# One power of eight columns on GpSimd, or two of four, each next to its variance

**Profiler page.** The page is one execution under the profiler, slowest core; times in us unless marked ns, Lnnn a source line. Parts: engine busy times, 40 slices in busy tenths (PEclk is TensorE's granted clock), DMA queues, the critical chain, the costliest instruction groups (busy, mean ns, idle before and its releaser), DMA issues.

```text
span 228.4 us, 4796 instructions
## 1 busy us (share of the span) xinstructions
PE 162.9 (71%) x1236; PEld 123.9 (54%) x1237; DVE 197.0 (86%) x693; ACT 170.1 (74%) x276; POOL 69.0 (30%) x141
## 2 busy tenths in 40 slices
PE   8769999999999999954433287777768101196672
PEld 7559999899999999943222121111121101195561
DVE  1666899999999999987678799999999998579983
ACT  3689989989999999762500379999999152499990
POOL 4067657734344444422000123334441000000000
PEclk9999999999999999995555589999999855559999
DMA  4862222222222000000000000000000000025574
GB/s 113 235 178 76 76 75 79 73 76 75 74 75 78 30 20 1 3 0 0 0 0 1 0 0 4 0 0 0 0 0 0 0 0 0 1 76 154 162 209 138
DMA packets 23982, 11.88 MB, mean 52 GB/s; under 512 B 1504, under 2 KB 23840, under 8 KB 23968
## 3 DMA queue, kind: packets, MB, share of 16 engines
q1 hardware_dynamic: 23968, 11.71, 17.6%
HBM read 7.52 MB, written 4.19 MB: 51 GB/s over the span
## 4 chain that ended last, share of the span: by engine, by line
DVE 39%; PE 37%; ACT 11%; issue 6%; DMA 1%; SPq 1%; POOL 1%; ACTq 1%; DVEq 0%; POOLq 0%
DVE top L1000 16%; DVE junk L735 6%; PE ps L1160 6%; PE ps L1141 5%; ACT u_all L624 5%; PE ps L1152 5%; ACT junk L624 5%; PE ps L1131 3%; PE ps L1126 3%; PE ps L1102 3%; PE ps L1117 2%; PE ps L1110 2%; DVE h L719 2%; DVE h L709 2%; PE ps L1095 2%
## 5 line engine op out<-in xcount | busy, mean ns | idle before, releaser
L1000 DVE MAX8 top<-ps 128x8 f16<-128x172 f32 (+1 forms) x180 | 43.9, 332 | 0.0
L600 ACT ACTIVATE h<-ps,deq 128x1024 f32 (+1 forms) x32 | 34.6, 1169 | 1.9 <-PE ps L1263 1.9
L404 POOL TENSOR_TENSOR h<-h,minus_half 128x8 f32<-128x8 f32 (+1 forms) x20 | 27.8, 1390 | 1.9 <-POOL h L391 0.3
L558 ACT ACTIVATE h<-x_sb,h 128x127 f32<-128x127 f32 (+1 forms) x64 | 26.3, 488 | 1.9 <-DVE h L677 1.8
L1285 PE MATMUL ps<-w12T,h2q 128*128 128x128 bf16 x256 | 19.2, 237 | 10.5 <-DVE h2q L1056 10.4
L667 DVE BATCH_NORM_STATS2 h<-x_sb 128x6 f32<-128x256 f32 (+1 forms) x64 | 23.0, 417 | 3.6 <-DMA x_sb<-in_x 3.6
L1256 PE MATMUL ps<-w12T,hq 128*128 128x512 bf16 x63 | 19.8, 395 | 8.7 <-DVE top L1000 5.0
L585 ACT ACTIVATE u_all<-h,round_up,s_quant 128x512 f32 (+1 forms) x15 | 12.6, 849 | 16.6 <-DVE s_quant L977 16.6
L1263 PE MATMUL ps<-hq,w12T 128*128 128x512 bf16 x64 | 19.9, 393 | 5.6 <-ACT h L600 5.3
L1285 PEld LDWEIGHTS ps<-w12T,h2q 128*128 128x128 bf16 x256 | 16.7, 107 | 13.0 <-DVE h2q L1056 6.3
L709 DVE TENSOR_SCALAR h<-x_sb,h 128x128 f32<-128x128 f32 (+1 forms) x64 | 18.9, 363 | 1.6 <-POOL h L404 1.6
(11 more groups left out here) (192 smaller groups left out, 378.2 us busy)
## 6 DMA issues: line engine op xcount, KB each, us to landing
x_sb<-in_x SPq DMA_DIRECT2D x16, 256.0 KB, 3.0
out_x<-x_sb SPq DMA_DIRECT2D x16, 256.0 KB, 2.3
h<-in_ctx SPq DMA_DIRECT2D x16, 154.0 KB
h<-in_L_ffn_w SPq DMA_DIRECT2D x2, 256.0 KB, 3.9
h<-in_L_xattn_Wk SPq DMA_DIRECT2D x1, 64.0 KB, 2.6
h<-in_L_xattn_Wv SPq DMA_DIRECT2D x1, 64.0 KB, 2.5
h<-in_L_xattn_Wq SPq DMA_DIRECT2D x1, 64.0 KB, 2.5
h<-in_L_xattn_bv SPq DMA_DIRECT2D x1, 64.0 KB, 3.4
```

Source lines behind the costliest of these rows:

```text
L404: pool.tensor_tensor(rstd[r][:, cols], var[r][:, cols], minus_half[:, cols], ALU.pow).then_inc(rstd_ready, 1)
L558: last = act.activation(x_hat[r][:, j * E:j * E + E - 1], group(x_sb, g, j, 1)[:, 0:E - 1], ACT.Identity, scale=rstd[r][:, j:j + 1], bias= ...
L600: act.activation(h2[:, bass.ds(c * (KB * GT) + k * (2 * GT), 2 * GT)], ps[:, 4 + 2 * k:6 + 2 * k, :].rearrange("p a b -> p (a b)"), ACT.Ge ...
L1000: last = dve.max(dst[:, at:at + TOP], ps[:, 2 * k:2 * k + 2, n:HID:SEG2])
```

**Starting point.**

| what | value |
|---|---|
| time, median of 3 | 230.61 us (230.33 to 230.79) |
| profiled execution: own time, span | 230.15 us, 228.4 us |
| busy: PE, DVE, ACT, POOL | 162.9, 197.0, 170.1, 69.0 us |
| chain that ended last | DVE 39%, PE 37%, ACT 11%, issue 6%, POOL 1% |

**Reference program.**

```python
def _layernorm(x, axis=-1, eps=1e-05):
    m = jnp.mean(x, axis=axis, keepdims=True)
    v = jnp.var(x, axis=axis, keepdims=True)
    return (x - m) / jnp.sqrt(v + eps)
...
    x = x + _L0_xattn_ref(_layernorm(x, axis=-1), ctx_1024, ctx_1024, mask_SxS2_bk1, ...)
    x = x + _L0_ffn_ref(_layernorm(x, axis=-1), L0_ffn_ln_g, L0_ffn_ln_b, L0_ffn_w1, L0_ffn_w2)
...
    def _L0_ffn_ref(x, ln_g, ln_b, w1, w2):
        h = _layernorm(x, ln_g, ln_b)
        h = _qlinear(h, w1)
        h = jax.nn.gelu(h, approximate=False)
        return _qlinear(h, w2)
```

**Change tried.** The power is split. The four variances of x are raised right behind their own variance instruction, and the four of h right behind theirs, one turn earlier in GpSimd's program than before (the turn in which the variance is made). Each has its own buffers and its own semaphore, and the consumers on DVE and ScalarE wait for that one. The copy of candidates (`keep_candidates`) moves ahead of the variance of h.

```diff
-        var, rstd = ring(P, 2 * G), ring(P, 2 * G)
+        x_var, x_rstd, h_var, h_rstd = ring(P, G), ring(P, G), ring(P, G), ring(P, G)
...
             def x_variance(g, r):
                 wait_apart(pool, x_stats, g + 1, pool_went_on)
-                pool.tensor_scalar(var[r][:, 0:G], x_stat[r][:, :, 2], 1.0, VAR_X, ALU.mult, ALU.add).then_inc(var_ready, 1)
+                pool.tensor_scalar(x_var[r], x_stat[r][:, :, 2], 1.0, VAR_X, ALU.mult, ALU.add).then_inc(x_var_ready, 1)
+
+            def x_scale(g, r):
+                wait(pool, xhat_ready, g - 1)
+                pool.wait_ge(x_var_ready, g + 1)
+                pool.tensor_tensor(x_rstd[r], x_var[r], minus_half[:, 0:G], ALU.pow).then_inc(x_rstd_ready, 1)
 
             def h_variance(g, r):
 
                 wait_apart(pool, h_stats, g + 1, pool_went_on)
-                pool.tensor_scalar(var[(r + H_NORM) % 2][:, G:2 * G], h_stat[r][:, :, 2], 1.0, VAR_H, ALU.mult, ALU.add).then_inc(var_ready, 1)
-
-            def scales_of(i, r):
-
-                wait(pool, xhat_ready, upto(i - 1))
-                wait(pool, hhat_ready, i - 1 - H_NORM)
-                pool.wait_ge(var_ready, upto(i + 1) + upto(i - ATTEND))
-                cols = slice(0 if runs(i) else G, 2 * G if runs(i - H_NORM) else G)
-                pool.tensor_tensor(rstd[r][:, cols], var[r][:, cols], minus_half[:, cols], ALU.pow).then_inc(rstd_ready, 1)
+                pool.tensor_scalar(h_var[r], h_stat[r][:, :, 2], 1.0, VAR_H, ALU.mult, ALU.add).then_inc(h_var_ready, 1)
+
+            def h_scale(g, r):
+                wait(pool, hhat_ready, g - 1)
+                pool.wait_ge(h_var_ready, g + 1)
+                pool.tensor_tensor(h_rstd[r], h_var[r], minus_half[:, 0:G], ALU.pow).then_inc(h_rstd_ready, 1)
...
             def phase_a(i, r):
                 if runs(i):
                     x_variance(i, r)
-                if runs(i) or runs(i - H_NORM):
-                    scales_of(i, r)
+                    x_scale(i, r)
...
+                if runs(i - LARGEST):
+                    keep_candidates(i - LARGEST, (r + LARGEST) % 2)
                 if runs(i - ATTEND):
                     h_variance(i - ATTEND, (r + ATTEND) % 2)
-                if runs(i - LARGEST):
-                    keep_candidates(i - LARGEST, (r + LARGEST) % 2)
+                    h_scale(i - ATTEND, (r + ATTEND) % 2)
...
             def negate_mean(g, r):
-                dve.wait_ge(rstd_ready, g + 1)
+                dve.wait_ge(x_rstd_ready, g + 1)
...
             def h_norm(g, r):
-                dve.wait_ge(rstd_ready, g + H_NORM + 1)
+                dve.wait_ge(h_rstd_ready, g + 1)
```

More of the change, by code:

```diff
@@ L241, in build @@
         bv_ready, g_ready, neg_mean_ready = sem("bv_ready"), sem("g_ready"), sem("neg_mean_ready")
-        x_stats, h_stats, var_ready, rstd_ready, xhat_ready, hhat_ready = (sem(n) for n in ("x_stats", "h_stats", "var_ready", "rstd_ready", "xhat_ready", "hhat_ready"))
+        x_stats, h_stats, x_var_ready, h_var_ready = (sem(n) for n in ("x_stats", "h_stats", "x_var_ready", "h_var_ready"))
+        x_rstd_ready, h_rstd_ready, xhat_ready, hhat_ready = (sem(n) for n in ("x_rstd_ready", "h_rstd_ready", "xhat_ready", "hhat_ready"))
         ctxT_full, ctxT_out, xT_full, xT_out = (sem(n) for n in ("ctxT_full", "ctxT_out", "xT_full", "xT_out"))
@@ L558, in x_norm @@
                     last = act.activation(x_hat[r][:, j * E:j * E + E - 1], group(x_sb, g, j, 1)[:, 0:E - 1], ACT.Identity,
-                                          scale=rstd[r][:, j:j + 1], bias=neg_mean[r][:, j:j + 1])
+                                          scale=x_rstd[r][:, j:j + 1], bias=neg_mean[r][:, j:j + 1])
                 last.then_inc(xhat_ready, 1)
@@ L674, in negate_mean @@
             def negate_mean(g, r):
-                dve.wait_ge(rstd_ready, g + 1)
+                dve.wait_ge(x_rstd_ready, g + 1)
                 wait(dve, xhat_ready, g - 1)
-                dve.scalar_tensor_tensor(neg_mean[r][:, :], x_stat[r][:, :, 1], -1.0, rstd[r][:, 0:G], ALU.mult, ALU.mult).then_inc(neg_mean_ready, 1)
+                dve.scalar_tensor_tensor(neg_mean[r][:, :], x_stat[r][:, :, 1], -1.0, x_rstd[r], ALU.mult, ALU.mult).then_inc(neg_mean_ready, 1)
             def largest_score(g, r):
@@ L704, in h_norm @@
             def h_norm(g, r):
-                dve.wait_ge(rstd_ready, g + H_NORM + 1)
+                dve.wait_ge(h_rstd_ready, g + 1)
                 wait(dve, hT_full, g - 1)
-                scale = rstd[(r + H_NORM) % 2]
                 for j in range(G):
-                    last = dve.tensor_scalar(h_hat[r][:, j * E:(j + 1) * E], group(x_sb, g, j, 1), h_stat[r][:, j, 1:2], scale[:, G + j:G + j + 1],
+                    last = dve.tensor_scalar(h_hat[r][:, j * E:(j + 1) * E], group(x_sb, g, j, 1), h_stat[r][:, j, 1:2], h_rstd[r][:, j:j + 1],
                                              ALU.subtract, ALU.mult)
```

**Effect.** The kernel now needs 0.55% more time.

| kernel | median | runs | profiled execution: time, span | POOL busy | DVE busy |
|---|---|---|---|---|---|
| before | 230.61 us | 230.24 to 230.98 | 230.15, 228.4 us | 69.0 us | 197.0 us |
| after | 231.55 us | 231.34 to 232.42 | 232.24, 230.5 us | 73.7 us | 197.9 us |

The medians lie 0.9 us apart; over all runs the ratio is 1.0055, with a 95% interval of 1.0036 to 1.0074: the change made the kernel slower.

The account below looks back on a forecast made before the run. The prediction took the first stage to be bound by a chain along PE, with DVE also full. Steady turns gave nothing and the drain 0.17 us: 230.61 - 0.17 = 230.4 us, range 229.6 to 231.4.

Parts of the forecast that it names:

- What bounds the stage: First stage, to about 107 us: PE and DVE both busy 9 tenths or more, chain of waits along PE, 5.55 us a turn.
- The price of the powers: GpSimd, each turn: one power of 1.64 us becomes two of 1.01 us, 0.38 us more GpSimd time.
- The time at which the scale of x arrives: GpSimd to DVE, steady turns: within 0.1 us of its old time, still just ahead of DVE; nothing won or lost.
- The slack of DVE: Steady turns: DVE has only some 0.05 us to spare before it takes the scale of x.
- the predicted way: GpSimd, steady turn: from the variance of h at 67.38 to the end of the power of x at 70.07 at the latest.
- The gain in the drain: After the last variance of h: gap to its power falls from 0.46 to 0.29 us, 0.17 us off the path, once.
- The way named for the slower side: Scale of x 0.15 us later than counted: DVE loses about 0.1 us in each of 12 turns, 231.6 us; slower 0.23.
- The rival reason: GpSimd and DVE: the second power and its hand-off cost by being there, whenever the scale of x arrives; no chance given.

**Why the prediction was wrong.**

The main cause of the 0.9 us: the power of x now waits in GpSimd's queue behind the power of h. The power of the variance is the scale by which x or h is normalised, and DVE uses the scale of x at once, for the negated mean. The way from the start of the variance of h to the end of the scale of x takes 2.79 us instead of 2.59, DVE had only 0.07 to 0.15 us to spare before it uses that scale, and with DVE nearly full from there on, every steady turn went from 5.55 to 5.75 us. Against this loss stands a gain of about 0.7 us at the end of the stage, from the earlier copy of candidates. Of it 0.17 us had been foreseen, at another wait.

- **What bounds the stage.** PE and DVE were both read as nearly full, with the chain of waits along PE. After the change the chain that ended last has DVE at 53% of the span (39% before), PE at 11% (37%) and GpSimd at 6% (1%), and a delay of the scale of x came out almost whole: with the copy put between the two powers, the scale came another 0.18 us later, the turn grew by another 0.17 us and the kernel took 234.95 us against 230.39 us of the kernel before (1.65 us of that is the wait of the second probe of the search, for that copy). A chain through the full PE did not mean that a delay on DVE is absorbed.
- **The price of the powers.** It was 1.01 us for four columns and 1.64 us for eight, read from the trace before; after, the four-column powers took 1.01 us. This held.
- **The time at which the scale of x arrives.** This is the step that failed. It was put at 0.1 us after its old time at most, still ahead of DVE. It came 0.20 us later. The hand-off from a variance to its power was counted as 0.29 us from start to start, from one place in the old trace; in the new order it took 0.34 and 0.35 us, and there are two of them in a row. The slack of DVE was read as small, and an error of 0.1 us was larger than the slack. The trace before had two signs of it. Its hand-offs took 0.28 to 0.30 us in the steady turns, but up to 0.37 us in earlier ones. And the prediction read one turn, in which DVE took the scale 2.74 us after the variance of h began; in every other turn it took it after 2.66 us, so that even the predicted way of 2.69 us would have been late there:

```profile
34.15 0.20 POOL L391 TENSOR_SCALAR h<-h 128x4 f32<-128x4 f32 x1 [0.47 <-DVE h L667]
34.52 1.64 POOL L404 TENSOR_TENSOR h<-h,minus_half 128x8 f32<-128x8 f32 x1 [0.17 <-POOL h L391]
...
73.00 0.20 POOL L396 TENSOR_SCALAR h<-h 128x4 f32<-128x4 f32 x1 [3.03 <-DVE h L667]
...
73.95 1.64 POOL L404 TENSOR_TENSOR h<-h,minus_half 128x8 f32<-128x8 f32 x1
...
75.66 0.15 DVE L677 SCALAR_TENSOR_TENSOR h<-h 128x4 f32<-128x4 f32 x1
```

- **The hand-off itself.** The power reads what the variance before it wrote, and the kernel has a wait for a semaphore between the two. The trace after shows 0.15 us of idle time ahead of each power of the steady turns, where the old order had 0.09 us (68.24 to 68.33). Why it is longer in the new order stays open. The Trainium skill, "GPSIMD Engine Reference", section "Instruction dispatch", says that a Pool instruction which reads partitions that another of its cores wrote in the preceding one needs a wait on that one's semaphore. Here the power reads the very tile that the variance wrote, partition by partition, and no run leaves the wait out.
- **How the delay is passed on.** Two kinds of turn alternate in the loop. They took 5.62 and 5.50 us before, and 5.82 and 5.69 us after, so each lost about 0.2 us. From the variance of h to the negated mean it was 2.74 and 2.66 us, and is 2.82 in both: DVE has to wait. From there to the next variance it was 2.88 and 2.84 us, and is 3.00 and 2.87. Most of that second part lies in the longer turn, where the normalisation of h now begins 0.23 us after the negated mean (83.62 to 83.85) and before began 0.11 us after it (70.12 to 70.23). So 0.15 us of the 0.39 us of two turns were lost behind the wait, not in it; the prediction had no term for that, and its cause is not shown. The rows are of the kernel before, then of the kernel after:

```profile
70.23 1.12 DVE L709 TENSOR_SCALAR h<-x_sb,h 128x128 f32 x4
```

```profile
83.62 0.16 DVE L680 SCALAR_TENSOR_TENSOR h<-h 128x4 f32<-128x4 f32 x1
83.85 1.11 DVE L711 TENSOR_SCALAR h<-x_sb,h 128x128 f32 x4
```

- **The gain in the drain**, the last turns, in which the pipeline empties. It was put at 0.17 us, from the gap between the last variance of h and its power. That gap gave only 0.05 to 0.07 us. The gain was elsewhere: the second probe of the search had waited 0.59 us for the copy of candidates, which stood behind the variance of h. With the copy ahead of that variance alone, the kernel took 229.68 us against 230.39 us. The wait is a line of its own in the old trace, at 100.41 us, and had no term in the prediction.
- **The way named for the slower side** was the mechanism that took place: a scale of x that comes later than counted. It was given a delay of 0.15 us beyond the count, 0.1 us a turn and 231.6 us. The scale came 0.10 us beyond the count and the turn lost 0.2 us, twice as much, while the drain gave back some 0.7 us instead of 0.17. That 231.6 lies so near to the measured 231.55 us is luck: the loss of a turn and the gain at the end were both larger than counted and partly cancel, and the runs scatter from 231.34 to 232.42 us. That this way was given less weight than no change follows from the mis-sized arrival.

The rival reason, that a second power costs by being there, falls. With the variance instruction of h taken out, both powers remain, the way is shorter by 0.34 us, the turn is 5.52 us and the kernel takes 228.42 us against 230.39 us. Nor were the DVE instructions slowed that run beside the powers: the residual (the addition to x), now beside the power of x, took 344 ns on average before and after, and the subtraction of the row maximum, now beside the power of h, 479 and 478 ns. The Trainium skill, "GPSIMD Engine Reference", section "Specifications", says that GpSimd and VectorE share their SBUF interfaces and contend in some cases; beside the powers these rows, each with one input in PSUM (`ps`), show none of it.

Open remains one longer hand-off on GpSimd, in the seventh turn of the changed kernel: the power of x came 0.70 us after its variance, where the steady turns have 0.35. It is part of the 0.57 us that the changed kernel lost from the first to the fifth variance of h. It is there again (0.71 us) with the copy put back behind the variance of h, and not (0.35 us) without the variance instruction of h; its cause is not shown.

**What to carry to other kernels.**

Where an engine off the critical path delivers to a full engine with a margin of 0.1 us, count its new order from start to start, with every hand-off at the longest length that the trace shows, and let the forecast lean to slower if the count is within the error of the margin. Splitting an instruction costs its fixed part a second time (here two powers of 1.01 us for one of 1.64 us) and one more hand-off. It should pay if the result that is used first is also made first; here it was not, and no run had the power of x ahead of that of h. When a change moves an instruction past a wait, list who waits for that instruction anywhere in the program: the gain here sat at a consumer that the change was not about.

**What the hardware showed beyond that.**

In the sixth turn, DVE's negated mean of four columns, 0.15 to 0.17 us in the steady turns, took 1.22 us, and ended with an instruction of GpSimd that subtracts two tiles of 512 columns (kernel after; the kernel before has the same pair, 1.23 beside 1.27 us):

```profile
31.04 1.27 POOL L445 TENSOR_TENSOR w_q<-h 128x512 bf16<-128x512 f32 x1
31.10 1.22 DVE L680 SCALAR_TENSOR_TENSOR h<-h 128x4 f32<-128x4 f32 x1
```

It looks as if the small instruction was held until the large one let go of something both need. Without the variance instruction of h it began 0.31 us after the large one and still ended with it, after 0.97 us (30.33 to 31.30); in the other four kernels it took 1.22 or 1.23 us. No run separates the two, so the cause is not shown. The time is the same before and after, and has no part in the result.
